# The order of nine VectorE operations in a chunk of a test-time-training scan

### What does this kernel compute?

```python
def _ln_l2_bwd(Z, tgt, g, b):
    mu = Z.mean(-1, keepdims=True)
    var = ((Z - mu) ** 2).mean(-1, keepdims=True)
    std = jnp.sqrt(var + EPS_IN)
    xh = (Z - mu) / std
    gxh = (g * xh + b - tgt) * g
    return (D * gxh - gxh.sum(-1, keepdims=True) - xh * (gxh * xh).sum(-1, keepdims=True)) / (D * std)

def step(carry, inp):
    W1c, b1c = carry
    xq, xk, xv, et = inp
    Z1 = xk @ W1c + b1c
    grad = _ln_l2_bwd(Z1, xv - xk, g, bb)
    Attn1 = jnp.tril(xq @ xk.swapaxes(-1, -2))
    b1_bar = b1c - jnp.tril(et) @ grad
    Z1_bar = xq @ W1c - et * Attn1 @ grad + b1_bar
    last_eta = et[..., -1, :, None]
    W1n = W1c - (last_eta * xk).swapaxes(-1, -2) @ grad
    b1n = b1c - (last_eta * grad).sum(-2, keepdims=True)
    return ((W1n, b1n), xq + _ln(Z1_bar, g, bb, EPS_IN))
```

### What was edited?

VectorE's operations of a chunk are put in another order; their number, their operands and their semaphores stay as they are. Before: y, statistics, yc, reciprocal, zc, m, product, gradient, gradient sum. After: statistics, y, reciprocal, yc, m, zc, product, gradient, gradient sum. The wait for the statistics stands ahead of the reciprocal as before, and the wait for the row factor, once a tile, moves behind the statistics together with y.

```diff
                         dve.wait_ge(z_ready, c + 1)
+                        nc.vector.bn_stats(st[:], twice).then_inc(stat_done, 1)
                         if n == 0:
                             dve.wait_ge(g2_ready, T + 1)
                         nc.vector.tensor_tensor_reduce(out=y[:], in0=z, in1=g2l[:, p, n, :], scale=1.0, scalar=0.0,
                                                        op0=ALU.mult, op1=ALU.add, accum_out=ysum[:]).then_inc(y_done, 1)
-                        nc.vector.bn_stats(st[:], twice).then_inc(stat_done, 1)
+                        dve.wait_ge(stat_done, c + 1)
+                        nc.vector.reciprocal(rq[:], st[:, 2:3]).then_inc(rq_ready, 1)
                         dve.wait_ge(y_done, c + 1)
                         nc.vector.scalar_tensor_tensor(out=yc[:], in0=ysum[:].broadcast_to([P, HD]), scalar=-1.0 / HD, in1=y[:],
                                                        op0=ALU.mult, op1=ALU.add).then_inc(yc_done, 1)
-                        dve.wait_ge(stat_done, c + 1)
-                        nc.vector.reciprocal(rq[:], st[:, 2:3]).then_inc(rq_ready, 1)
-                        nc.vector.scalar_tensor_tensor(out=zc[:], in0=st[:, 1:2].broadcast_to([P, HD]), scalar=-ZW / HD, in1=z,
-                                                       op0=ALU.mult, op1=ALU.add).then_inc(zc_done, 1)
                         dve.wait_ge(root_ready, c + 1)
                         dve.wait_ge(yc_done, c + 1)
                         nc.vector.scalar_tensor_tensor(out=m[:], in0=u, scalar=root[:], in1=yc[:],
                                                        op0=ALU.mult, op1=ALU.add).then_inc(m_ready, 1)
+                        nc.vector.scalar_tensor_tensor(out=zc[:], in0=st[:, 1:2].broadcast_to([P, HD]), scalar=-ZW / HD, in1=z,
+                                                       op0=ALU.mult, op1=ALU.add).then_inc(zc_done, 1)
                         dve.wait_ge(m_ready, c + 1)
                         nc.vector.tensor_tensor_reduce(out=junk[:], in0=z, in1=m[:], scale=rq[:], scalar=0.0,
                                                        op0=ALU.mult, op1=ALU.add, accum_out=e[:]).then_inc(e_done, 1)
```

### What did one profiled run look like?

The page is one execution under the profiler, slowest core; times in us unless marked ns, Lnnn a source line. Parts: engine busy times, 40 slices in busy tenths (PEclk is TensorE's granted clock), DMA queues, the critical chain, the costliest instruction groups (busy, mean ns, idle before and its releaser), DMA issues. The chain is left out here.

```text
span 3234.3 us, 127310 instructions
## 1 busy us (share of the span) xinstructions
PE 2192.6 (68%) x49112; PEld 1617.7 (50%) x49112; DVE 2751.5 (85%) x10608; ACT 1331.9 (41%) x4829; POOL 1108.9 (34%) x1329
## 2 busy tenths in 40 slices
PE   0000000277777759999999999999999999656689
PEld 0000000144444447777776776777777677423379
DVE  8799999888888868888888888888888888699966
ACT  0300200045555535555455555555555555334355
POOL 0000000068888843333333333333333333244300
PEclk9999999999999965555555555555555555566789
DMA  4000000123333322222222222222222222223212
GB/s 164 0 0 0 0 0 0 53 102 133 133 133 132 129 82 46 46 46 43 46 46 46 46 45 46 43 46 46 46 46 46 45 46 46 72 96 109 68 64 102
DMA packets 379976, 197.15 MB, mean 61 GB/s; under 512 B 260016, under 2 KB 349368, under 8 KB 378296
## 3 DMA queue, kind: packets, MB, share of 16 engines
q1 hardware_dynamic: 369400, 189.38, 20.6%
q10 hardware_dynamic: 10048, 0.43, 0.2%
HBM read 98.14 MB, written 91.52 MB: 59 GB/s over the span
## 5 line engine op out<-in xcount | busy, mean ns | idle before, releaser
L1009 POOL TENSOR_TENSOR scan_lhs<-scan_raw_sb,scan_pair_mask 128x128 f32<-128x128 f32 x392 | 170.4, 455 | 1015.6 <-ACT scan_raw_sb L1048 1015.6
L1071 ACT ACTIVATE scan_sc_root<-scan_st 128x1 f32<-128x1 f32 x784 | 159.0, 203 | 624.2 <-DVE scan_st L1275 619.9
L1149 PE MATMUL scan_z_ps<-scan_grad,scan_lhs_scaled 32*32 32x32 f32 x6264 | 301.9, 246 | 117.6 <-DVE scan_grad L1292 96.2
L1001 POOL TENSOR_SCALAR scan_kq_blocks<-scan_kq_compact,constants 128x256 f32<-128x256 f32 x392 | 356.6, 926 | 9.4 <-DMA scan_kq_compact<-dram_kq_features 9.4
L728 PE MATMUL ps_qk<-constants,proj_w_nat 128*128 128x128 f32 x8 | 2.2, 434 | 510.0 <-DMA proj_b_row<-in_ttt_b_dram 510.0
L1155 PE MATMUL scan_w_ps<-scan_grad,scan_lhs_scaled 32*64 32x32 f32 x6264 | 341.8, 300 | 0.0
L424 DVE SCALAR_TENSOR_TENSOR pool<-pool,limits 128x12768 f32<-128x12768 f32 (+2 forms) x24 | 322.1, 13421 | 12.5 <-ACT pool L409 11.7
L1081 ACT ACTIVATE scan_lhs_scaled<-scan_lhs,scan_sc_rq 128x128 f32<-128x128 f32 x784 | 315.1, 402 | 16.6 <-DVE scan_sc_rq L1280 8.2
L1149 PEld LDWEIGHTS scan_z_ps<-scan_grad,scan_lhs_scaled 32*32 32x32 f32 x6264 | 190.9, 140 | 250.2 <-DVE scan_grad L1292 239.1
L1273 DVE CUSTOM_DVE_ANT_0 scan_sc_y<-scan_z_ps,scan_g_lr 128x32 f32<-128x32 f32 x784 | 149.9, 191 | 174.2 <-PE scan_z_ps L1149 155.9
L1155 PEld LDWEIGHTS scan_w_ps<-scan_grad,scan_lhs_scaled 32*64 32x64 f32 x6264 | 237.2, 199 | 50.2
(11 more groups left out here) (283 smaller groups left out, 5717.9 us busy)
## 6 DMA issues: line engine op xcount, KB each, us to landing
dram_scan_rows<-proj_row SPq DMA_DIRECT2D x98, 272.0 KB, 2.1
scan_rows<-dram_scan_rows SPq DMA_DIRECT2D x784, 34.0 KB, 2.0
dram_kq_features<-proj_kqT SPq DMA_DIRECT2D x98, 256.0 KB, 2.1
scan_kq_compact<-dram_kq_features SPq DMA_DIRECT2D x196, 128.0 KB, 2.4
image<-in_x_dram SPq DMA_DIRECT2D x8, 1568.0 KB, 19.9
dram_q_tokens<-proj_qk_rotated SPq DMA_DIRECT2D x98, 128.0 KB, 1.7
dram_scan_outputs<-scan_zbar SPq DMA_DIRECT2D x784, 16.0 KB, 1.6
fin_z<-dram_scan_outputs SPq DMA_DIRECT2D x14, 896.0 KB, 5.0
```

The lines of the kernel that those rows point to most:

```text
L1001: nc.gpsimd.tensor_scalar(kqE[:, p, :, :, j // 2, j % 2, :], kqc[:, j // 2, :, p * CH:(p + 1) * CH, :], k.chan_head[:, j % 2:j % 2 + 1], N ...
L1149: last = nc.tensor.matmul(out[rows_of(r)], pairs[rows_of(r)], grads[rows_of(r)], start=False, stop=True)
```

### How long did it take before?

| what | value |
|---|---|
| median of 3 runs | 3235.26 us (3231.2 to 3238.64) |
| the profiled execution: own time, span | 3236.11 us, 3234.3 us |
| VectorE busy in the span | 2751.5 us (85%) |
| TensorE busy, ScalarE busy, GpSimd busy | 68%, 41%, 34% |
| idle of VectorE before y (784 chunks) | 174.2 us, of it 155.9 us ended by TensorE's z |
| idle of VectorE before m | 1.7 us, of it 1.4 us ended by ScalarE's root |
| mean of one: y, m, product with z, gradient | 191, 282, 251, 282 ns |

### What was expected?

VectorE was taken to set the scan's pace, through the distance from z to the gradient, 784 times. Saving 0.03 us at m less 0.02 given back nets 0.01 us a chunk, 8 us in all: 3227 us, range 3208 to 3248.

### Faster or slower?

The kernel needs nearly the same time, 0.47% more.

The changed kernel took 3250.0 us (3246.5 to 3252.1), against 3234.3 us (3231.2 to 3238.6) for the kernel before (now five runs; three of them gave the 3235.26 us above): a ratio of 1.0047, 95% interval 1.0032 to 1.0061. It is slower by 0.47%, about 16 us. The span of the profiled execution grew from 3234.3 to 3244.7 us. Ahead of the scan it was 0.98 in the kernel before and 0.75 in the kernel after, and the scan began at 1178.6 and 1177.9 us all the same.

A forecast was written before the change was run, and what follows sets the result against it.

The forecast's parts named there:

- the subtraction runs 0.38 to 0.55; m starts at 0.59: On VectorE, yc was to run 0.38 to 0.55 us after the statistics start, with m following at 0.59.
- The expected gain of 0.03 us at m: Ahead of m in each chunk: the limit passes from the root to the sum, saving 0.03 us.
- The statistics held y back 0.15 us: At the chunk's start on VectorE: the statistics, now first, hold the next operation back 0.15 us.
- the reciprocal started at 0.27: On VectorE behind y, which takes 0.19 us: the reciprocal was to start near 0.27 us after the statistics start.
- The centred z behind m: Between m and the product: it takes its own slot, product 0.31 us after m instead of 0.29, giving back 0.02 us.
- the earlier scaled operands: Reciprocal and scaled operands come 0.12 us earlier, but TensorE waits for the gradient, so nothing was counted.
- The way to slower that the prediction named: m holds the centred z, which holds the product: 0.40 us, not 0.29; 0.08 net lost 784 times, 3298 us; slower: chance 0.22.
- Its milder form: The same holding by m and the centred z, with 0.02 us net lost a chunk, giving 3251 us.
- The multiplication by 784: Over the scan: the distance from z to the gradient counts 784 times, so 0.01 us a chunk gives 8 us.

### Why was the prediction wrong?

The prediction was 3227 us, 8 us faster, with a range up to 3248 us; the kernel took 3250.0 us against 3234.3 us, 0.47% slower.

**The main cause.** m waits for two results, the root from ScalarE and yc, the product y less its mean, from VectorE. Of two waits ahead of one instruction, the first written is part of the instruction and the second becomes an instruction of its own that only waits, a bare wait, as the trace's records show. In the old order yc was done by then in 666 of the 784 chunks (its bare wait passed while m still had to wait for the root); the root, whose wait m carries, ended last, and m started 0.03 us behind it. In the other 118 yc, stretched, ended last and m started 0.115 us behind it. The new order lets the root end at 0.47 and yc at 0.56 us of the chunk, so the bare wait ends last: it passes 0.04 us behind yc and m starts 0.065 us behind that, 0.10 behind yc, at 0.67 in place of 0.62. With the order of the two waits exchanged, and nothing else, m starts at 0.60 and the changed kernel takes 3229.9 us, 0.9977 times the kernel before (0.9967 to 0.9987), where it was 1.0047 times. The same exchange in the old order, where the root ends last, makes that kernel slower too: m at 0.70, 0.11 behind the root, ratio 1.0034 (1.0020 to 1.0048). So the loss comes from which of the two waits is the bare one when the new order makes yc end last, and not from the order of the operations by itself.

The Trainium skill, Perfetto Trace Analysis, section "DVE / Act Engine Instruction (TENSOR_ADD, Activation, etc)", has a VectorE instruction pushed into a wait queue, after which the sequencer decodes the next one. This would fit the traces: an m whose own wait ends last starts 0.03 to 0.04 us behind its release, and one that has to come behind a bare wait starts 0.065 to 0.08 us later than that wait. That the bare wait keeps m out of that queue is argued from this, not measured.

**The step that failed** was "the subtraction runs 0.38 to 0.55; m starts at 0.59": that m follows the end of yc as soon as it had followed the end of the root. The first half was good: yc ran 0.37 to 0.56. The 0.04 us from release to start was taken from a place where the wait that ends last is part of the instruction; here it was 0.10. The expected gain of 0.03 us at m became a loss of 0.05 us.

**The other steps.** The statistics held y back 0.15 us, as foreseen, and the reciprocal started at 0.27. The centred z behind m was to cost 0.02 us; it cost nothing, since it starts 0.17 behind m and not 0.19, and the product still starts 0.29 behind m. Moved alone, it left the time at 0.9991 (0.9982 to 1.0001). That the earlier scaled operands are worth nothing held as well: of TensorE's 119.2 us of idle time before the products that complete z, 100.9 us are ended by the gradient (96.2 of 117.6 before).

**The way to slower that the prediction named**, a centred z that is held by m and itself holds the product, did not happen. Its milder form was put at 3251 us and 3250.0 came; that the figures meet is chance, as the product did not start later behind m. The statistics, y, reciprocal and yc in the new order with the centred z left ahead of m took 1.0061 times the kernel before (1.0044 to 1.0078), at least all of the loss.

**The size.** 0.048 us in 784 chunks is 38 us, and 16 came between the medians (10 between the two profiled executions, 13 within the scan of their traces). Also the exchange of the waits brought 0.07 us a chunk at m, 53 us, and only 20 at the end. The multiplication by 784 was wrong in the prediction as well: of eight chunks in a tile two take 2.153 and 2.11 us in every kernel, whatever VectorE does, because TensorE still has other products when the gradient is ready; and in a third m ends at 0.92 to 0.93 whether it starts at 0.60, 0.62 or 0.67.

Of the 38 us at m, 14 were given back between the gradient and the next chunk, on TensorE's side. The other 11 are what changes in stretching left, since operations that overlap work of GpSimd got longer or shorter with the shift. Stretching of yc, which ends last in every chunk now, delayed m by 17 us more; m and the gradient were stretched by 32 us less (m from 24 to 12 us, the gradient from 23 to 3); and the products and gradients started some 5 us later in sum behind what they wait for. All of yc, m, gradient and gradient sum together were stretched by 82 us before and 59 after, and that difference alone is not what the chain got back.

The Trainium skill, GPSIMD Engine Reference, section "Specifications", says that GpSimd shares its SBUF interfaces with VectorE and contends with its instructions that have two SBUF inputs. The trace of the kernel before agrees: yc, m and the gradient, which read SBUF alone, were stretched (m to as much as 0.64 us from 0.25), the product, which takes z from PSUM, never by more than 0.001 us (0.249 to 0.252 in 784, of which 297 overlap an operation of GpSimd). Two SBUF inputs and an overlap are not enough for it, though: 300 gradients overlapped one in either kernel, and 89 were stretched before and 5 after. As no kernel without GpSimd's work was run, that GpSimd is the cause is argued and not shown.

### What carries over to other kernels?

Where an instruction has two waits, write first the one that will end last, and look at this again whenever the order of the work changes, for it may change which one that is. The idle time in front of an instruction does not tell whether a bare wait ended last: m had 81.5 us of it, with no releaser named, where the bare wait did, but also 52.6 us, of which 2.1 were named, where only the centred z had been moved out of the time before it, and 27.6 us, with none named, with the waits exchanged in the new order. The distance from the end of the last producer to the start of the instruction tells: 0.033 to 0.036 us where the instruction carried the wait that ended last, 0.10 to 0.115 us where the bare wait did. One has to look at what else stands between: 0.083 us was measured without a bare wait at the end where the centred z started only as yc ended. Chunks in which two releases happen to come in the other order are worth a look before anything is changed; the kernel before had 118 of them, with 0.115 us. A gain or loss per turn of a loop is to be multiplied by the turns in which that engine ends last, not by all.

### What did the hardware show unexpectedly?

An instruction behind a bare wait that ended last started 0.065 to 0.08 us after that wait had passed, and 0.07 to 0.08 us later behind its producer (0.104 against 0.035 us, 0.112 against 0.033) than where it carried that wait itself; where the bare wait had passed earlier and no other operation was in the way, the start was 0.033 to 0.036 us behind the release. An operation of 128x32 behind m starts 0.17 us after m's start, while m takes 0.25 us, so one independent operation fits between an operation and the one that needs its result. With a shift of 0.05 us against GpSimd's operations the sum of stretched time went from 82 to 59 us in a scan of 1.6 ms, and that is more than the 16 us by which the whole kernel changed.
